# A graph-network kernel: edge tiles of 128 in passes of two over 12 nodes, fp32 rows in place of bf16 pieces

## The chip, the cores and the metric

The kernel runs on one core of one Trainium2 chip. The metric is the device time of one launch in microseconds, from the first to the last instruction with the launch around it. Three runs of the kernel before gave 3974.95, 3976.24 and 3977.01 us; the profiled execution is a fourth one.

## What is computed

3125 nodes of 128 features, 100,000 edges (`src`, `dst`, a type out of 16), sorted by `dst`. Cut to what matters here:

```python
x = layernorm(x + linear(layernorm(segment_sum(x[src], dst)) * gamma + beta))
h = x
for l in range(3):
    h_rel = segment_sum((h @ W_rel[l][etype])[src], dst) + h @ W_loop[l] + b_rel[l]
    z = (h @ W_gat[l]).reshape(n, 4, 32)
    el, er = (z * attn_l[l]).sum(-1), (z * attn_r[l]).sum(-1)
    e = leaky_relu(el[src] + er[dst], 0.2)
    ex = exp(e - segment_max(e, dst)[dst])
    h_gat = segment_sum(ex / segment_sum(ex, dst)[dst] * z[src], dst) + b_gat[l]
    hc = concat([h_rel, h_gat]) @ W_fuse + b_fuse
    if l == 0: hc = hc * sigmoid(concat([hc, mean(edge_weight)]) @ W_gate + b_gate)
    h = relu(hc)
out = layernorm(x + h)
```

## The kernel before, in words

**Prologue.** SyncE (SP) loads the three edge lists as 100 rows of 1000 (L243), then the weights and `x`. TensorE (PE) transposes the lists, so that tile t holds 125 consecutive edges, one on each partition. VectorE (DVE) finds how many nodes each group of tiles spans (L752 to L771); from that the number of rounds is worked out: a round covers, for each group, a window of W nodes counted from its first node.

**Dense stage** (first segment sum, 400 groups of 2 tiles, windows of 12 nodes). For each tile DVE makes two one-hot matrices (L936: `dst` window and high part of `src`, 300 columns; L937: low part of `src`, 128 columns), PE multiplies them into counts (`count_edges`), ScalarE (ACT) keeps those (L1176), PE multiplies the counts with `x` in three bf16 pieces (`feed`, 75 matmuls for a block of 40 groups), and GpSimd (POOL) adds a block's 40 results into `acc` (L368), one block behind.

**Three layers.** Each opens with rows of h (128 features and the 4 values `el`) being made: POOL stages chunks of 500 nodes (L439), PE turns them (`rows_product`), ACT copies them to `rows` twice, as fp32 and as the first bf16 piece (L1299, L1300), DVE takes the second and third piece (L1130 to L1134), and SP writes them to a table in DRAM, 324 floats a row (L282). There are slots for 5 chunks of the 7, so chunks 5 and 6 wait for the first writes. Then PE spreads `er` over all partitions (`spread_er`), which ACT copies to `er_b` (L1222).

The sweep over the edges follows: 40 rounds of a loop body called a super, each 5 passes of 4 tiles over a window of W=20 nodes. POOL gathers the source rows, one indirect DMA of 128 rows a tile (L424), into a ring of 20 tiles, when the pass that used the slots has ended; it also copies the next super's indices (L420). DVE works out the scores of each edge against all 20 nodes of the window and 4 heads (L977 to L993, 320 columns each), and a bf16 one-hot of type and node, 16x20 columns (L999). ACT takes the exponentials (L1235). PE does, for a tile, three bf16 matmuls of 320 columns (the pieces of the row against the one-hot), one fp32 matmul of 80 (the row against the weights) and one of 80 (ones against the weights, the denominators); then `project` multiplies the super's aggregates with `wrel_sb` and `wgat_sb`. ACT keeps aggregates and projections (L1197 to L1211), DVE adds them into `acc` at the windows' places (L831), a super later.

Each engine has one program written out by hand; order is set by that and by counting semaphores. A branch for widely spread `el` (`exact`) isn't taken in this profile: it has no row of L983's window loads (L303). A line of PE in the profile is mostly L464, since all matmuls go through the helper `mm`.

Of the kernel before, what the change touches and what calls it, by code (L numbers as in the profile page):

```python
# [6 lines left out]
I32 = mybir.dt.int32  # L7
BF16 = mybir.dt.bfloat16
# [13 lines left out]
TILES = E // P  # L22
KT = 4
PASSES = TILES // KT
NP = 5
TS = NP * KT
RING = (0, 1, 2, 0, 1)
SUPERS = PASSES // NP
W = 20
RC = R * W  # L30
HC = H * W
CH = 500
CHUNKS = -(-N // CH)
NPAD = CHUNKS * CH
CT = CH // P
CH2 = CT * D
PARTS = 3
SPLIT = D + H
ROW = SPLIT + PARTS * D // 2
SLOTS = TS // CT  # L40
LOOPED = (CHUNKS - 1) // 2 * 2
ER_EARLY = 3
LOOPED_ROWS = SLOTS // 2 * 2
SR = 100
SC = E // SR
SK = SC // P
HK = SK // 2
NR = -(-N // W)
HI = N // P
GT = 2  # L50
W0 = 12
GROUPS = TILES // GT
GB = 40
BLOCKS = GROUPS // GB
NB = GB * W0
RW0 = HI * W0
NR0 = -(-N // W0)
DEPTH = 4
FEEDS = HI * 3
BASES = 8  # L60
# [39 lines left out]
def build(nc, x, src, dst, etype, eweight, w0, b0, gamma, beta, wrel, brel, wloop, wgat,  # L100
          attnl, attnr, bgat, wfuse, bfuse, wgate, bgate, out, tables, x1_dram, most_dram):
    ctx = ExitStack()
    with ctx:
# [31 lines left out]
        wr_b = sb("wr_b", [128, H, P])  # L135

        dst_t = sb("dst_t", [P, TILES])
        ety_t = sb("ety_t", [P, TILES])
        src_t = sb("src_t", [P, TILES + TS], I32)
        gmin0 = sb("gmin0", [P, PASSES])  # L140
        gbase = sb("gbase", [P, PASSES])
        base_i = sb("base_i", [P, SUPERS, 8], I32)
        rounds_f = sb("rounds_f", [P, 4])
        rounds_i = sb("rounds_i", [P, 2], I32)
# [4 lines left out]
        el_all = sb("el_all", [P, CHUNKS * CT, H])  # L149
        gmx = sb("gmx", [P, H])  # L150

        idx = sb("idx", [128, 2, TS], I32)
        rows_all = sb("rows", [128, TS, ROW])
        rows = rows_all[0:P, :, :]
        var = sb("var", [P, 3, CHUNKS * CT])
        rows_b = rows[:, :, :].bitcast(BF16)
        rel = sb("rel", [P, 3, KT, RC], BF16)
        wts_all = sb("wts", [128, 3, KT, HC])
        wts = wts_all[0:P, :, :, :]
        agg_flat = sb("agg_flat", [128, 5 * CH])  # L160
        agg = agg_flat[:, 0:NP * (RC + HC)].rearrange("p (a c) -> p a c", a=NP)
        part = sb("part", [128, 3, NP * W])
        ld = sb("ld", [P, TILES])
        iota16 = sb("iota16", [P, RC], F16)
        far = sb("far", [P, TS, W])
        relkey = sb("relkey", [P, TILES])
        att = sb("att", [P, 2, KT, H, W])
        raw, score = att[:, 0, :, :, :], att[:, 1, :, :, :]
# [64 lines left out]

        block = ctx.enter_context(nc.Block())

        seq = lambda a: a.rearrange("(p n) -> p n", p=SR)
        col = lambda a: a.rearrange("(d a) -> d a", a=1)


# [1089 lines left out]
```

## Time and profile before

| | us |
|---|---|
| three runs, median | 3976.24 |
| profiled execution, its own time | 3982.1 |
| its span, first to last instruction | 3980.3 |
| prologue, up to the first one-hot of the dense stage | 65.9 |
| dense stage and what follows it, up to the first gather | 459.7 |
| first gather of layer 1 to last gather of layer 1 | 1052.3 |

Rows give the start in microseconds from the span's start, the time an operation took, engine, line, operation and operands. Behind them stands, in brackets, how long the engine was idle before and on whom it waited; "issue" is a wait for nothing that the profile shows. PE is matmuls, PEld weight loads, SPq and POOLq the queues' own instructions. The clock column is the granted TensorE clock as a share of 2.4 GHz, the DMA column the busy share of 16 DMA engines.

### The profile page before, as it was taken

To read this page: it belongs to the slowest core of one execution; us is meant where nothing else is said; L and a number is where in the kernel's file an instruction comes from. 1 tells how busy PE (TensorE), PEld (TensorE's weight loads), DVE (VectorE), ACT (ScalarE), POOL (GpSimd) and SP (SyncE) were. 2 spreads that over 40 slices of the span, in tenths; PEclk is the share of its full clock that TensorE was granted. 3 is DMA by queue.
4 is the path that set the end of the run, shared out by engine and by line. 5 is a ranking of instruction groups with operands and counts; after the bars stand their busy time and mean duration, and the time that the engine had idled before them with its cause. 6 is when DMAs were issued, how large, how long until landed. Compare 5 with 4: busy or idle time off the path is not lost.

```text
span 3980.3 us, 81107 instructions
## 1 busy us (share of the span) xinstructions
PE 3311.6 (83%) x23930; PEld 2612.6 (66%) x23930; DVE 2715.8 (68%) x8800; ACT 1005.9 (25%) x2567; POOL 2603.9 (65%) x2980
## 2 busy tenths in 40 slices
PE   4999288888889888588988888888688888888986
PEld 2444257777777777267777777776377777777774
DVE  7998556666666666566666666666666666666666
ACT  2554232222222222322222222221322222222222
POOL 1222357777777776177777777775377777777772
PEclk9999699999999999799999999998899999999998
DMA  2000044444444444144444444443244444444442
GB/s 55 2 1 1 32 118 127 125 126 125 126 126 125 125 126 112 45 119 127 125 126 126 125 127 125 126 127 99 81 126 126 126 126 126 126 126 126 127 125 69
DMA packets 136712, 423.93 MB, mean 107 GB/s; under 512 B 40346, under 2 KB 57632, under 8 KB 136368
## 3 DMA queue, kind: packets, MB, share of 16 engines
q0 software_dynamic: 115200, 398.28, 37.1%
q1 hardware_dynamic: 21424, 24.80, 2.0%
q14 instruction: 73, 0.60, 0.0%
q8 instruction: 15, 0.25, 0.0%
HBM read 407.39 MB, written 15.54 MB: 106 GB/s over the span
## 4 chain that ended last, share of the span: by engine, by line
POOL 30%; PE 28%; issue 19%; DVE 11%; DMA 8%; ACT 1%; DVEq 1%; POOLq 1%; ACTq 0%; SPq 0%
POOL rows L424 30%; PE banks L464 27%; DMA rows<-table,idx 6%; DMA table<-rows 2%; DVE rel L937 2%; DVE rel L936 2%; DVE att L991 1%; DVE rel L999 1%; DVE rows L1133 1%; DVE att L993 1%; ACT agg_flat L1197 1%; DVE mwin L983 0%; DVE mwin L985 0%; POOL idx L420 0%; POOL acc L368 0%
## 5 line engine op out<-in xcount | busy, mean ns | idle before, releaser
L424 POOL DMA_INDIRECT rows<-table,idx x2400 | 2417.3, 1007 | 822.9 <-issue 771.5
L464 PE MATMUL banks<-rel,rows 125*128 125x320 bf16 x7200 | 1241.3, 329 | 410.5 <-ACT agg_flat L1197 190.1
L464 PEld LDWEIGHTS banks<-rel,rows 125*128 125x128 bf16 x7200 | 721.7, 106 | 779.9 <-ACT agg_flat L1197 289.1
L977 DVE TENSOR_TENSOR att<-far,rows 125x320 f32<-125x320 f32 x600 | 295.4, 492 | 775.3 <-DMA rows<-table,idx 772.4
L1235 ACT ACTIVATE wts<-att 125x320 f32<-125x320 f32 x600 | 282.9, 472 | 1804.7 <-DVE att L993 1804.7
L464 PEld LDWEIGHTS banks<-wts,rows 125*128 125x128 f32 x4800 | 667.2, 210 | 33.0
L464 PE MATMUL banks<-wts,rows 125*128 125x80 f32 x4800 | 662.8, 285 | 0.0
L464 PE MATMUL banks<-wts,ones 125*128 125x80 f32 x4800 | 638.1, 276 | 0.0
L999 DVE TENSOR_SCALAR rel<-iota,relkey 125x320 bf16<-125x320 f16 x2400 | 593.1, 311 | 0.0
L464 PEld LDWEIGHTS banks<-wts,ones 125*128 125x128 f32 x4800 | 590.1, 194 | 0.0
L464 PE MATMUL banks<-agg_flat,wrel_sb 128*128 128x100 f32 x3936 | 461.8, 276 | 2.0 <-ACT agg_flat L1197 2.0
L464 PEld LDWEIGHTS banks<-agg_flat,wrel_sb 128*128 128x128 f32 x3936 | 449.4, 192 | 2.5 <-issue 2.5
L1197 ACT ACTIVATE agg_flat<-banks 128x400 f32<-128x400 f32 x606 | 303.4, 501 | 270.2 <-PE banks L464 255.8
L991 DVE SCALAR_TENSOR_TENSOR att<-att 125x320 f32<-125x320 f32 x600 | 295.3, 492 | 52.7
L984 DVE TENSOR_TENSOR att<-att,er_b 125x320 f32<-125x320 f32 x600 | 296.2, 494 | 20.9
L993 DVE TENSOR_TENSOR att<-att,mwin 125x320 f32<-125x320 f32 x600 | 295.4, 492 | 20.4
L368 POOL TENSOR_TENSOR acc<-acc,wts 128x12 f32 x400 | 86.2, 215 | 279.6 <-ACT wts L1166 181.6
L936 DVE TENSOR_SCALAR rel<-iota,relkey 125x300 bf16<-125x300 f16 x800 | 236.4, 296 | 13.0 <-PE banks L464 10.5
L464 PE MATMUL banks<-rel 125*128 125x300 bf16 x800 | 186.6, 318 | 40.9 <-DVE rel L937 38.0
L937 DVE TENSOR_SCALAR rel<-iota,acc 125x128 bf16<-125x128 f16 x800 | 201.2, 251 | 0.0
L831 DVE TENSOR_TENSOR acc<-acc,part 128x60 f32 x615 | 134.5, 219 | 95.0 <-ACT part L1211 30.4
L464 PEld LDWEIGHTS banks<-rel 125*128 125x128 bf16 x800 | 54.8, 100 | 186.5 <-DVE rel L937 171.1
(200 smaller groups left out, 1973.4 us busy)
## 6 DMA issues: line engine op xcount, KB each, us to landing
rows<-table,idx POOLq DMA_INDIRECT x2400
table<-rows SPq DMA_DIRECT2D x18, 632.8 KB
x_t<-h_t SPq DMA_DIRECT2D x1, 1750.0 KB, 5.7
er_b<-x_t SPq DMA_DIRECT2D x1, 1750.0 KB, 6.9
er_b<-in_x SPq DMA_DIRECT2D x1, 1562.5 KB
out_x<-er_b SPq DMA_DIRECT2D x2, 500.0 KB
out_x<-er_b SPq DMA_DIRECT2D x1, 562.5 KB
table<-rows SPq DMA_DIRECT2D x3, 158.2 KB
```

The source lines that it names most:

```text
L424: pool.indirect_dma_start(rows_all[:, t, 0:width], None, table[:, :], bass.IndirectOffsetOnAxis(ap=idx[:, b, t:t + 1], axis=0)).then_inc(g ...
L464: return nc.tensor.matmul(o, a, b, start=start, stop=stop)
L831: ins = v.tensor_tensor(a, a, part[:, 0:n3, i * W:(i + 1) * W], ALU.add)
L936: v.tensor_scalar(hot_hi[:, slot, :], iota16[:, 0:RW0], relkey[:, t], None, ALU.is_equal)
L937: ins = v.tensor_scalar(hot_lo[:, slot, :], iota16[:, 0:128], lo_t[:, t], None, ALU.is_equal)
L977: v.tensor_tensor(raw, spread(far[:, g0:g0 + KT, :], 2, H), spread(rows[:, g0:g0 + KT, D:D + H], 3, W), ALU.add)
L984: v.tensor_tensor(raw, raw, spread(er_w, 1, KT), ALU.add)
L991: lk(v.scalar_tensor_tensor(out=score_f, in0=raw_f, scalar=SLOPE, in1=raw_f, op0=ALU.mult, op1=ALU.max))
L993: v.tensor_tensor(score_f, score_f, spread(mwin[:, 1, :, :].rearrange("p h w -> p (h w)"), 1, KT), ALU.subtract).then_inc(S("scores_set"), 1)
L999: ins = v.tensor_scalar(rel[:, RING[i], t, :], iota16[:, :], relkey[:, bass.ds(sp_no * TS + (g0 + t), 1)], None, ALU.is_equal)
L1197: a_.activation(agg[:, i, :], bank[RING[i]][:, 0:RC + HC], ACT.Copy).then_inc(S("agg_kept"), 1)
L1235: a_.activation(wts[:, RING[i], :, :], score_f, ACT.Exp).then_inc(S("weights_set"), 1)
```

## The change

Tiles take 128 edges, so the lists are held as 98 rows of 1024: 97 full rows are one DMA, the last 672 edges another, and DVE fills the rest with a padding node first. There are 784 tiles in place of 800. A pass is 2 tiles over 12 nodes, a super 14 passes (28 tiles), a layer 28 supers; DVE works in batches of 4 tiles. The table row is 132 fp32 numbers; the bf16 pieces are gone, and with them the slots that chunks 5 and 6 waited for. Scores are per edge and head: once a super, DVE multiplies a node one-hot `hit` with the `er_b` windows (14 products of 96) and sums over the window; per batch it makes scores of 16 columns, four fp32 one-hots of 192 columns, and spreads the exponentials over the 12 nodes into `mov`, 240 columns a tile. PE does one fp32 matmul of 240 columns a tile; the denominators come in two halves a super. The next indices are copied by ACT. The dense stage uses the same tiles: 392 groups in 14 blocks, and one DVE instruction for the low one-hots of two tiles.

```diff
-KT = 4
-NP = 5
-W = 20
-ROW = SPLIT + PARTS * D // 2
+EP = 128
+SR = 98
+SC = 1024
+GT = 2
+NP = 14
+BT = 4
+W = 12
+ROW = SPLIT
...
+            sp.wait_ge(S("edges_padded"), 3)
             for i, a in enumerate((dst, etype, src)):
-                sp.dma_start(seq_i[i], seq(a)).then_inc(edges_loaded, 16)
+                sp.dma_start(seq_i[i][0:FULL, :], a[0:FULL * SC].rearrange("(p n) -> p n", p=FULL)
+                             ).then_inc(edges_loaded, 16)
+                sp.dma_start(seq_i[i][FULL:SR, 0:LAST], a[FULL * SC:E].rearrange("(p n) -> p n", p=1)
+                             ).then_inc(edges_loaded, 16)
...
-                                    if i == NP - 1:
-
-                                        nc.gpsimd.tensor_copy(idx[0:P, 1 - b, :], src_t[:, bass.ds((sp_no + 1) * TS, TS)]
-                                                              ).then_inc(S("idx_set"), 1)
-                                    for t in range(i * KT, (i + 1) * KT):
-
+                                    for t in range(i * GT, (i + 1) * GT):
                                         pool.indirect_dma_start(
-                                            rows_all[:, t, 0:width], None, table[:, :],
+                                            rows[:, t, 0:width], None, table[:, :],
                                             bass.IndirectOffsetOnAxis(ap=idx[:, b, t:t + 1], axis=0)
-                                        ).then_inc(gathered[i], 16)
+                                        ).then_inc(gathered[t // BT], 16)
...
+            def weight_sums(l, qa, half):
+
+                if half == 0:
+                    pe.wait_ge(S("den_kept"), qa + (l + 1))
+                for h in range(H):
+                    for t in range(GT):
+                        m = mm(bank[3][h * DH:(h + 1) * DH, half * HALF * W:(half + 1) * HALF * W], ones[:, 0:DH],
+                               mov[:, half * HALF:(half + 1) * HALF, t, RC + h * W:RC + (h + 1) * W],
+                               t == 0, t == GT - 1)
+                m.then_inc(S("halves_done"), 1)
...
+                            if i % 2 == 0:
+                                pe.wait_ge(S("movs_set"), qa * BATCHES + (i // 2 + 2))
+                            if i != 2:
+
+                                pe.wait_ge(S("agg_kept"), qa * NP + (2 * l + (i if i > 2 else i + 1)))
+                            for t in range(GT):
+                                m = mm(bank[RING[i]][:, 0:MC], rows[:, i * GT + t, 0:D], mov[:, i, t, :],
+                                       t == 0, t == GT - 1)
                             m.then_inc(S("passes_done"), 1)
-                            if i == 0:
-                                project(stage_no, qa)
+                            if i == 1:
+                                project(l, qa)
+                            if i % HALF == HALF - 1:
+                                weight_sums(l, qa, i // HALF)
...
+                        for k in range(BATCHES):
+                            b = slice(k * BT, (k + 1) * BT)
+                            lk = linker("score_steps", (qa * BATCHES + k) * 2)
+                            dve.wait_ge(gathered[k], (sp_no + 1) * (16 * BT))
+                            lk(v.tensor_tensor(score[:, b, :], rows[:, b, D:D + H], er_e[:, b, :], ALU.add))
+                            lk(v.scalar_tensor_tensor(out=score[:, b, :], in0=score[:, b, :], scalar=SLOPE,
+                                                      in1=score[:, b, :], op0=ALU.mult, op1=ALU.max))
+                            v.tensor_tensor(score[:, b, :], score[:, b, :], most_e[:, b, :], ALU.subtract
+                                            ).then_inc(S("scores_set"), 1)
+
+                            dve.wait_ge(S("halves_done"), qa * 2 + (1 if (k + 1) * BT <= TS // 2 else 2))
+                            for t in range(k * BT, (k + 1) * BT):
+                                v.tensor_scalar(mov[:, t // GT, t % GT, 0:RC], iota16[:, 0:RC],
+                                                relkey[:, bass.ds(sp_no * TS + t, 1)], None, ALU.is_equal)
+
+                            dve.wait_ge(S("exps_set"), qa * BATCHES + (k + 1))
+                            weights = mov[:, :, :, RC:MC].rearrange("p a t (h w) -> p (a t) h w", h=H)
+                            v.tensor_tensor(weights[:, b, :, :], spread(hit[:, b, :], 2, H), spread(ex[:, b, :], 3, W),
+                                            ALU.mult).then_inc(S("movs_set"), 1)
+                            if k == 3:
...
+                        exponent(0)
+                        keep_agg(NP - 2, qa)
+                        keep_agg(NP - 1, qa)
+
+                        a_.activation(idx[:, 1 - b, :], src_t[:, bass.ds((sp_no + 1) * TS, TS)], ACT.Copy
+                                      ).then_inc(S("idx_set"), 1)
+                        keep_den(qa, l)
                         exponent(1)
-                        keep_part(qa, stage_no)
-                        keep_agg(0, qa)
-                        exponent(2)
...
+                        keep_part(qa, l)
+                        for k in range(2, BATCHES):
+                            keep_agg(2 * k - 4, qa + 1)
+                            keep_agg(2 * k - 3, qa + 1)
+                            exponent(k)
...
-                        a_.activation(rows_b[:, slot, 2 * SPLIT:2 * SPLIT + D], pair[b][:, 0:tiles, 0:D], ACT.Copy)
-                        a_.activation(rows[:, slot, 0:SPLIT], pair[b][:, 0:tiles, 0:SPLIT], ACT.Copy
+                        a_.activation(rows[0:P, bass.ds(c * CT, tiles), :], pair[b][:, 0:tiles, 0:SPLIT], ACT.Copy
                                       ).then_inc(S("pair_kept"), 1)
```

POOL in the sweep of a layer, before: the gathers of a super's five passes (`DMA`, 4 tiles each), the waits between them, and the copy of the next super's indices ahead of the last four.

```order
L424 DMA rows<-table,idx 128x324 x4
L416 REGISTER_ALU
L424 DMA rows<-table,idx 128x324 x4
L416 REGISTER_ALU
L420 ISA
L420 COPY idx<-src_t 125x20
L424 DMA rows<-table,idx 128x324 x4
```

POOL at the same place in the changed kernel: the gathers stand in twos, of 132 numbers a row, up to the end of the super.

```order
L405 ISA
L414 ISA
L417 DMA rows<-table,idx 128x132 x2
L414 REGISTER_ALU
L417 DMA rows<-table,idx 128x132 x2
L414 REGISTER_ALU
```

The copy is gone from POOL, and there is a wait for every two gathers in place of every four.

PE at the start of a super before: one pass of 4 tiles, its projection, and the start of the next pass.

```order
L464 MATMUL banks<-rel,rows 128x320 x12
L640 REGISTER_ALU
L464 MATMUL banks<-wts,rows 128x80 x4
L646 REGISTER_ALU
L464 MATMUL banks<-wts,ones 128x80 x4
L464 MATMUL banks<-agg_flat,wrel_sb 128x100 x16
L464 MATMUL banks<-agg_flat,wgat_sb 32x100 x4
```

PE at the start of a super now: two passes of 2 tiles, then the projection of 14 windows.

```order
L457 MATMUL banks<-mov,rows 128x240 x2
L637 REGISTER_ALU
L457 MATMUL banks<-mov,rows 128x240 x2
L562 REGISTER_ALU
L457 MATMUL banks<-agg_flat,wrel_sb 128x168 x16
L457 MATMUL banks<-agg_flat,wgat_sb 32x168 x4
L634 REGISTER_ALU
```

20 matmuls for 4 tiles have become 4, and the projection stands behind the second pass, with 168 columns.

## Rows read from the trace of the kernel before

**Rows 1.** The page: span, and busy time of each engine with its instructions.
```profile
span 3980.3 us, 81107 instructions
PE 3311.6 (83%) x23930; PEld 2612.6 (66%) x23930; DVE 2715.8 (68%) x8800; ACT 1005.9 (25%) x2567; POOL 2603.9 (65%) x2980
```
**Rows 2.** The page, chain of work that ended last, by engine.
```profile
POOL 30%; PE 28%; issue 19%; DVE 11%; DMA 8%; ACT 1%; DVEq 1%; POOLq 1%; ACTq 0%; SPq 0%
```
**Rows 3.** Stretches: after the dense stage, layer 2: PE, PEld, DVE, ACT, POOL busy, clock, DMA, GB/s.
```profile
370.00:525.00 155.00, 78.93 (x321) 42.78 (x321) 70.32 (x131) 45.94 (x85) 39.43 (x99) 0.75 0.11 38
1705.00:2770.00 1065.00, 928.14 (x7240) 789.62 (x7240) 714.60 (x2284) 235.30 (x647) 811.92 (x838) 0.93 0.46 124
```
**Rows 4.** The gather's line: min/median/max ns and its first and last start.
```profile
L424 POOL DMA_INDIRECT rows<-table,idx x2400: 942/949/1659, 525.6 to 3905.5; - x185
```
**Rows 5.** Timeline: last gather of layer 1, first of layer 2.
```profile
1577.84 0.95 POOL L424 DMA_INDIRECT rows<-table,idx  x1 [0.30 <-issue]
...
1700.95 0.98 POOL L424 DMA_INDIRECT rows<-table,idx  x1 [36.43 <-issue]
```
**Rows 6.** Timeline inside layer 2: one gather alone, one beside DVE's additions, one beside its one-hots.
```profile
2107.98 0.95 POOL L424 DMA_INDIRECT rows<-table,idx  x1 [0.30 <-issue]
...
2109.23 1.12 POOL L424 DMA_INDIRECT rows<-table,idx  x1 [0.30 <-issue]
...
2109.81 0.49 DVE L991 SCALAR_TENSOR_TENSOR att<-att 125x320 f32<-125x320 f32 x1
...
2110.66 0.99 POOL L424 DMA_INDIRECT rows<-table,idx  x1 [0.30 <-issue]
2110.74 0.97 DVE L999 TENSOR_SCALAR rel<-iota,relkey 125x320 bf16<-125x320 f16 x4
```
**Rows 7.** Timeline, PE in a super: a pass's three kinds of matmul, the projection's two.
```profile
2106.62 1.80 PE L464 MATMUL banks<-rel,rows 125*128 125x320 bf16 x12 [1.62 <-ACT agg_flat L1197]
...
2108.26 1.01 PE L464 MATMUL banks<-wts,rows 125*128 125x80 f32 x8
...
2110.00 3.75 PE L464 MATMUL banks<-agg_flat,wrel_sb 128*128 128x100 f32 x32
...
2113.69 0.38 PE L464 MATMUL banks<-agg_flat,wgat_sb 128*32 128x100 f32 x8
```
**Rows 8.** Timeline, PE after the dense stage: four fp32 matmuls of 256 columns.
```profile
433.52 1.89 PE L464 MATMUL banks<-centre,agg_flat 128*125 128x256 f32 x8
```
**Rows 9.** Groups of instructions, DVE: busy, mean ns of one, idle before.
```profile
L977 DVE TENSOR_TENSOR att<-far,rows 125x320 f32<-125x320 f32 x600 | 295.4, 492 | 775.3 <-DMA rows<-table,idx 772.4
L831 DVE TENSOR_TENSOR acc<-acc,part 128x60 f32 x615 | 134.5, 219 | 95.0 <-ACT part L1211 30.4
```
**Rows 10.** Timeline between layers 1 and 2: the last rows kept, `er` spread, the test that POOL awaits.
```profile
1653.52 5.93 POOL L454 MEMSET acc<- 128x7000 f32 x1
...
1673.32 0.28 ACT L1299 ACTIVATE rows<-banks 125x128 bf16<-125x128 f32 x1 [12.77 <-DMA table<-rows]
...
1674.18 13.88 PE L464 MATMUL banks<-h_t,wr_b 128*125 x24 [19.29 <-issue]
...
1689.78 0.15 DVE L1031 TENSOR_SCALAR small<-small 125x1 int32<-125x1 f32 x1
```
**Rows 11.** Stretches in which tables are written, `x` is loaded, the output is written.
```profile
1680.00:1700.00 20.00, 19.32 (x44) 6.58 (x43) 5.25 (x15) 11.52 (x21) 0.00 (x0) 1.00 0.30 97
...
15.00:20.00 5.00, 3.62 (x16) 3.44 (x16) 3.89 (x7) 0.00 (x0) 0.00 (x0) 1.00 0.36 109
...
3970.00:3975.00 5.00, 0.00 (x0) 0.00 (x0) 0.00 (x0) 0.00 (x0) 0.00 (x0) 0.50 0.36 109
```
**Rows 12.** Timeline, prologue: DVE gets the edge lists.
```profile
10.38 1.86 DVE L728 CAST er_b<-er_b 100x1000 f32<-100x1000 int32 x3 [7.78 <-DMA er_b<-in_src]
```
**Rows 13.** Timeline, tail of the dense stage: last additions of a block, first DVE work after them.
```profile
420.60 0.21 POOL L368 TENSOR_TENSOR acc<-acc,wts 128x12 f32 x1 [0.18 <-POOL acc L368]
420.89 0.37 DVE L942 TENSOR_SCALAR acc<-acc 125x400 f32<-125x400 f32 x1 [39.68 <-POOLq L371]
```

More of the change, by code:

```diff
@@ L352, in add_sums @@
             def add_sums():
-                bases = [pool.alloc_register(f"sum_base{i}") for i in range(BASES)]
-                with pool.Fori(0, rounds0) as j:
+                bases = [pool.alloc_register(f"sum_base{i}") for i in range(NP)]
+                with pool.Fori(0, rounds) as j:
                     pool.wait_ge(S("bases0_set"), j + 1)
@@ L525, in dense_sums @@
             def dense_sums():
[L527 removed]
+                with pe.Fori(0, rounds) as j:
                     for k, b in blocks(pe):
@@ L714, in linker @@
                 return link
+            for i, pad in enumerate((N, 0, 0)):
+                v.memset(seq_i[i][PAD_ROW:SR, LAST:SC], pad).then_inc(S("edges_padded"), 1)
             link = linker("dve_prologue")
@@ L1122, in _ @@
                     k0 = stage_no * CHUNKS
-                    for c, tiles, b in chunks(dve, LOOPED_ROWS):
-                        slot = bass.ds((c if not isinstance(c, int) else c % SLOTS) * CT, tiles)
-                        full = rows[:, slot, 0:D]
-                        piece = [rows_b[:, slot, 2 * SPLIT + k * D:2 * SPLIT + (k + 1) * D] for k in range(PARTS)]
-                        left = rest[:, 0:tiles, :]
-                        lk = linker("piece_steps", (c + k0) * 2)
-                        dve.wait_ge(S("pair_kept"), c + (k0 + CHUNKS + 3))
-                        lk(v.tensor_tensor(left, full, piece[0], ALU.subtract))
-                        v.tensor_copy(el_all[:, bass.ds(c * CT, tiles), :], rows[:, slot, D:SPLIT]
-                                      ).then_inc(S("el_kept"), 1)
-                        lk(v.tensor_copy(piece[1], left))
-                        v.tensor_tensor(piece[2], left, piece[1], ALU.subtract).then_inc(S("table_rows"), 1)
-                        dve.wait_ge(S("table_rows"), c + (k0 + 1))
+                    for c, tiles, b in chunks(dve, LOOPED):
+                        dve.wait_ge(S("pair_kept"), c + (k0 + CHUNKS + 3))
+                        v.tensor_copy(el_all[:, bass.ds(c * CT, tiles), :], rows[0:P, bass.ds(c * CT, tiles), D:SPLIT]
+                                      ).then_inc(S("table_rows"), 1)
                 else:
```

527 lines of the change are left out of this document (233 added, 294 removed).

## The prediction

> **What bounds the kernel now.** I read the page first: of 3980.3 us PE is busy 83%, DVE 2715.8 us and POOL 2603.9 [rows 1]. That would make PE the bound, but the chain that ended last has POOL at 30%, "issue" at 19% and PE at 28% [rows 2], so I took the sweep apart. In layer 2's sweep PE is busy 928 of 1065 us at a clock of 0.93, POOL 812, DVE 715, and the DMA engines carry 124 GB/s at a share of 0.46 [rows 3]: nobody is full. The timeline shows who never rests: a gather of 0.95 us, 0.30 of "issue" ahead of it, the next gather [rows 6], 2400 times, 949 ns at the median [rows 4]. The first starts at 525.6 [rows 4] and the last of layer 1 at 1577.84 [rows 5]: 1052.3 us for 799 intervals, 1.317 us each, and 20 of them make a super of 26.3 us. DVE waits for gathers, 772.4 us ahead of L977 alone [rows 9]. **The sweep is bound by POOL: the number of gathers times their interval, whatever a gather brings.** Between two layers 123 us pass without a gather (1577.84 to 1700.95 [rows 5]), and what ends that is a chain through ACT, DMA, PE and DVE [rows 10].
>
> The interval is 1.25 us alone. Beside DVE's two-input additions the gather takes 1.12, beside its one-hots 0.99 [rows 6]; with the copy of the indices on POOL (an estimate of 0.4 us a super) this makes up the 1.317.
>
> **The change part by part.** All terms are against the profiled execution's own 3982.1 us, which is 5.9 above the median of the runs.
>
> *Gathers.* 784 a layer in place of 800. The interval loses the index copy (0.02 a gather, now ACT's). The two-input work of DVE doesn't vanish: 14 products of 96 columns a super and a batch's spread of 192 columns a tile stand where 20 tiles of 320-column passes stood, with 28 one-hots beside them. I take 1.30, between 1.25 (alone) and 1.36 (midway from 0.95 to 1.12 all the time, with 0.32 between). 783 x 1.30 = 1018 for 1052.3: **-34 a layer, -103.** A row of 528 bytes in place of 1296 I cost at nothing: DMA at 0.46 is no bound, and the interval is the issuing engine's. No row has another width, so the bounds are a gather of 0.85 (below) and one as now.
>
> *Start of a layer.* Chunks 5 and 6 waited for slots: ACT stood 12.77 us for the table's first writes and kept the last rows at 1673.32; the `er` spread of 13.88 us (24 matmuls) follows at 1674.18, then DVE's test at 1689.78, and POOL's first gather at 1700.95, 11 us later [rows 10, 5]. Without the wait, and without three pieces a chunk on DVE, I estimate the last rows at 1655.4, the spread over at 1670 and the test at 1671.7. The 11 us behind the test are then not waited for by the spread but by the table: it shrinks from 4.05 MB to 1.65 MB and at the 97 GB/s of [rows 11] is written in 17 us, by about 1670. First gather near 1673.7, **-27 a layer, -81**. DVE's copies of `el` can be held by POOL's memset, which ends at 1659.45 [rows 10]; that is hidden. What is late next is the copying of `er_b`, some 12 us after the gather starts, when only DVE waits for it, with a ring of 28 tiles ahead. If small rows write no faster than large ones by the row, little is won: -3 a layer, -9, is the other bound. The output goes in runs of 512 bytes at 109 GB/s [rows 11], as fast as the rest, so I stay near -81.
>
> *End of a layer.* The last gather is followed by a batch, a pass, the projection and the additions. A projection of 168 columns costs more than one of 100 (3.75 us for 16, 0.38 for 4 [rows 7]); by the 256-column matmuls, 1.89 for four fp32 [rows 8], or 0.47 each, 168 columns come to about 0.34, so 16 take 5.4. Fourteen additions of 219 ns [rows 9] take the place of five. **+3 a layer, +9.**
>
> *PE in the sweep.* A tile now costs one fp32 matmul of 240 columns, about 0.45 us by [rows 8], where 12 bf16 matmuls took 1.80, 4 of 80 columns took 1.01 and the denominators as much for every four tiles [rows 7]. A super of 28: 12.6 + 6.0 for the projection + 1.6 for the sums = 20.2 us, under POOL's 28 x 1.30 = 36.4. Costed at nothing; the cover is POOL's interval.
>
> *DVE in the sweep.* A super takes the `hit` and the 14 products (some 3.2 us), their sum over the window 1.6, seven batches of 2.3 to 2.5 (about 17), 14 additions with their registers 5.0 and 2 of waits: 29 us for 36.4. At nothing. The head of a super (5 us) and the additions are two lumps in which no slot is freed; the ring holds 28 gathers, so POOL doesn't see them as long as DVE's sum holds.
>
> *Dense stage.* 392 groups in place of 400, with the same 300 and 128 columns of one-hots a tile, the low ones of two tiles in one instruction; DVE stays at some 306 us (0.78 a group by my estimate, 0.76 before). Behind it the last block ends the stage: POOL's additions, the last at 420.60, release DVE's 420.89 after a wait of 39.68 [rows 13]. 28 in place of 40 at an estimate of 0.47 each are -5.6, and 75 feeds of 336 columns in place of 480 are -4.3. **-10.** This stretch runs at a clock of 0.75 with PE busy 78.93 of 155 us [rows 3].
>
> *Edge lists.* Before, 100 rows of 4 KB a list: DVE has them at 10.38 after an idle time of 7.78 [rows 12], so 1.2 MB came at 154 GB/s or more. Loads and writes with 125 partitions move 97 to 109 GB/s at a share of 0.30 to 0.36 of 16 engines [rows 11], which is 5 engines at about 20 GB/s; 154 is what 8 to 10 would give. The engine counts look like divisors of the partition count (5 of 125, 10 of 100). 97 is prime, so I take one engine: 3 x 397 KB at 20 to 22 GB/s, 54 to 60 us. The lists are there near 62 in place of 10.4, and everything of the prologue waits for them; PE's weight work that ran beside them gives 4 back. **+47**, bounds 0 (as before) and +57.
>
> The Trainium skill's page "DMA: Bandwidth & Descriptors", section "Why a DMA increments its semaphore by 16 and not by 1", says that a transfer is spread over the largest number of engines up to 16 that divides both sides' slowest dimension, 10 for 100 partitions and 1 for 127. The shares of the trace agree; by the rule the term is +47 with confidence, without it the sum would be -185.
>
> *Sum.* -103 - 81 + 9 - 10 + 47 = -138: 3844 against 3982.1, and **3838** against the median.
>
> **The rivals.**
>
> 1. *A gather costs less for a shorter row.* If 528 bytes bring it from 0.95 to 0.85, 0.1 x 2352 = -235: 3603. For it: no row excludes that part of 0.95 goes by bytes. Against: the minimum is 942 and the median 949 [rows 4] under changing DMA load, which a time set by bytes would not show.
>
> 2. *The edge lists come as fast as before* (the engine count isn't a divisor's): no +47, 3791. For it: only three partition counts are seen. Against: 125 partitions at a third of the engines.
>
> 3. *DVE's traffic stretches the gathers.* At 1.36 the interval takes 0.06 x 2352 = 141 back: 3979, no change. For it: 1.12 beside L991 [rows 6]. Against: beside one-hots it is 0.99.
>
> 4. *One-hots lock POOL out.* If a gather can't be issued while a one-hot runs, 28 of 0.2 us make a super 42 us: 84 x 5.6 = +470, 4308, slower. Against: in [rows 6] four one-hots ran 0.97 us beside a gather that took 0.99, not 1.9. The Trainium skill's page "SBUF — State Buffer", section "Who interferes with whom", has such a full lock for VectorE's two-port modes, which a one-hot may enter; the gather of 0.99 doesn't show it.
>
> 5. *PE becomes the bound at the low clock* (the other side). The 20.2 us a super are at the full clock; the matmuls of 240 fp32 columns in bursts of two leave PE 55% busy. At half the clock (1.2 GHz) they are 40.4, more than 36.4: 84 x 4.0 = +336, **4174**. For it: a PE busy 51% had a granted clock of 0.75 after the dense stage [rows 3]. Against: at a lower clock PE's share rises, and in the sweep it had 0.93. It decides from 38.0 us a super, where all that is won is lost (138 / 84 = 1.6).
>
> 6. *DVE becomes the bound*, at 38.5 us a super in place of 29 (small instructions with more fixed cost than I take, waits for ACT's exponentials within a batch): 84 x 2.1 = +176, 4014.
>
> A second round over the edges would double the sweep; the windows of 12 nodes hold every pass of 256 edges in these inputs (at most 10 nodes), so less than 0.01.
>
> **How the numbers follow.** Forecast 0.66; rival 1 0.09, rival 2 0.12, rival 3 0.04, rival 4 0.02, rival 5 0.04, rival 6 0.03. The forecast's own range is 3780 to 3915: the start of layers at its lower bound adds 72, an interval of 1.28 or 1.33 moves it by -47 or +71. With rival 2 at its low end (3791, less the same -47 and a shorter tail) and an interval of 1.34 at the high end the range is **3700 to 3930**; rival 1 for the most part, and 3 to 6, are left out, 0.2 together. A measurement of this kernel can tell about 0.2%, 8 us, from no change. Faster: the forecast, rivals 1 and 2 and half of 3, 0.89; same 0.02; slower 0.09.
>
> **What would show it.** In the profile after: the first 128 rows' consumer on DVE near 62 us in place of 10.38 (else rival 2); gathers 2352 with a median near 0.95 and 1018 us from the first to the last of a layer (0.85: rival 1; 1.36 an interval: rival 3; 42 us a super: rival 4); 99 us between the last gather of a layer and the first of the next in place of 123; POOL's idle time ahead of a gather "issue" and not DVE or PE. If it reads DVE or PE there, rival 5 or 6 is it: PE's clock tells which. The forecast is wrong if a super is over 38 us for any reason, or if the gap between layers stays above 115.

## The result and the profile after

The changed kernel takes 3836.28 us (median of 4, 3828.35 to 3845.54), the one before 3976.62: a ratio of 0.9643, 95% interval 0.9627 to 0.9658. The forecast was 3838. The sum behind it was less good than that: of its four blocks two missed by 28 and by 20 us, in opposite directions, and a third by 12. By the profiled executions (3828.35 against 3982.1, 153.8 less):

| term | forecast | measured |
|---|---|---|
| gathers, first to last of a layer, three layers | -103 | -130.8 |
| starts and ends of the layers | -81 + 9 | -67.1 |
| dense stage, first one-hot to the next DVE work behind it | -10 | +9.5 |
| prologue | +47 | +34.7 |
| sum | -138 | -153.7 |

The page of the changed kernel: span, busy times, chain by engine.

```profile
span 3826.6 us, 61909 instructions
PE 2496.8 (65%) x13358; PEld 1895.8 (50%) x13358; DVE 2270.4 (59%) x8888; ACT 812.6 (21%) x2626; POOL 2589.4 (68%) x2803
...
POOL 33%; PE 23%; DVE 15%; issue 15%; DMA 5%; DVEq 4%; POOLq 3%; ACT 1%; SPq 1%; ACTq 0%
```

PE lost 815 us of work [rows 1] and POOL 15. The sweep is still POOL's gathers: of their 750.7 us of idle time 707.4 are "issue", and the rest, put down to PE, is never more than 0.3 us at a time, the usual gap. So most of PE's 815 us had stood beside the gathers and is not in the time. Stretches of the changed kernel, in the prologue, while the table is written, and in layer 2 (columns as in [rows 3]):

```profile
5.00:35.00 30.00, 0.00 (x0) 0.00 (x0) 0.00 (x0) 0.00 (x0) 0.00 (x0) 1.00 0.06 26
...
1631.00:1652.00 21.00, 19.40 (x69) 10.13 (x67) 13.64 (x19) 12.25 (x21) 13.01 (x7) 0.95 0.29 67
1652.00:1655.00 3.00, 2.98 (x7) 1.06 (x7) 0.00 (x0) 1.85 (x4) 0.00 (x0) 1.00 0.36 80
...
1700.00:2640.00 940.00, 614.04 (x3348) 498.03 (x3346) 541.19 (x2302) 162.44 (x624) 717.27 (x731) 0.80 0.21 53
```

In the prologue one DMA engine of 16 (0.06) moves 26 GB/s while every engine is idle. In the sweep DMA traffic fell from 124 to 53 GB/s and PE's clock from 0.93 to 0.80, at 65% busy. Its gathers by line (min, median, max ns), and the timeline rows that answer to [rows 5], [rows 12] and [rows 13]:

```profile
L417 POOL DMA_INDIRECT rows<-table,idx x2352: 940/944/1887, 546.1 to 3749.2; - x196
```
```profile
49.83 1.90 DVE L724 CAST er_b<-er_b 98x1024 f32<-98x1024 int32 x3 [46.51 <-DMA er_b<-in_src]
...
465.04 0.57 DVE L847 TENSOR_SCALAR ld<-ld 128x784 f32<-128x784 f32 x1 [43.88 <-POOLq L369]
...
1555.23 0.94 POOL L417 DMA_INDIRECT rows<-table,idx  x1 [0.30 <-issue]
...
1650.94 0.15 DVE L1031 TENSOR_SCALAR small<-small 128x1 int32<-128x1 f32 x1
...
1657.96 1.13 POOL L417 DMA_INDIRECT rows<-table,idx  x1 [11.20 <-issue]
...
1808.92 2.45 DVE L956 TENSOR_TENSOR prod<-hit,er_b 128x96 f32<-128x96 f32 x14
1810.64 1.55 POOL L417 DMA_INDIRECT rows<-table,idx  x1 [0.30 <-issue]
1811.41 1.55 DVE L965 TENSOR_REDUCE er_e<-prod 128x112 f32<-128x1344 f32 x1
```

The median gather is the same as before with 2.5 times fewer bytes (944 for 949 ns), and the interval went from 1.317 to 1.288 us. Between the layers 102.7 us pass in place of 123.1. DVE's wait at the end of the dense stage got longer, 43.88 for 39.68. Once a super a gather takes 1.55 us: it begins in the products and ends 0.82 us after the last of them.

The dense stage shows a thing that was in no step of the forecast. GpSimd's additions in groups (busy, mean ns of one), from 100 to 385 us, of the kernel before and of the changed one, and two of the changed kernel's in the timeline:

```profile
L368 POOL TENSOR_TENSOR acc<-acc,wts 128x12 f32 x324 | 70.4, 217 | 259.7 <-ACT wts L1166 181.6 <-POOL acc L368 77.0 <-issue 1.1
```
```profile
L366 POOL TENSOR_TENSOR acc<-acc,agg_flat 128x12 f32 x258 | 164.3, 637 | 129.6 <-issue 86.6 <-POOL acc L366 43.0
```
```profile
330.52 0.57 POOL L366 TENSOR_TENSOR acc<-acc,agg_flat 128x12 f32 x1 [0.18 <-POOL acc L366]
331.27 0.58 POOL L366 TENSOR_TENSOR acc<-acc,agg_flat 128x12 f32 x1 [0.18 <-POOL acc L366]
```

Such an addition of 12 columns takes 0.57 us in place of 0.21, and they follow at 0.75 us, the period of DVE's groups: one addition for each two-operand one-hot (L919, new). The mean of 637 ns mixes three sorts. By the trace, 161 of the 258 additions took 0.5 to 0.6 us, 69 took 0.2 to 0.3 as before, and one took 10.46 us and one 32.99. The last one began while DVE made its one-hots without a pause, and ended when DVE had none left to make:

```profile
157.86 32.99 POOL L366 TENSOR_TENSOR acc<-acc,agg_flat 128x12 f32 x1 [1.58 <-issue]
...
190.30 0.48 DVE L919 TENSOR_TENSOR rows<-iota,acc 128x256 bf16<-128x256 f16 x1
...
191.02 0.21 POOL L366 TENSOR_TENSOR acc<-acc,agg_flat 128x12 f32 x1 [0.18 <-POOL acc L366]
```

POOL no longer waits for ACT (181.6 us of idle time before, none now): in this stage POOL has become the bound.

### The profile page after: what moved, and what is told of

The parts are those of the page before. It is cut to its first block, busy times and chain, and to the rows that moved or that the text cites. A ratio compares the mean times of both kernels' runs of the same rounds, so it can differ in the third digit from the quotient of the medians.

```text
span 3826.6 us, 61909 instructions
## 1 busy us (share of the span) xinstructions
PE 2496.8 (65%) x13358; PEld 1895.8 (50%) x13358; DVE 2270.4 (59%) x8888; ACT 812.6 (21%) x2626; POOL 2589.4 (68%) x2803
## 4 chain that ended last, share of the span: by engine, by line
POOL 33%; PE 23%; DVE 15%; issue 15%; DMA 5%; DVEq 4%; POOLq 3%; ACT 1%; SPq 1%; ACTq 0%
POOL rows L417 28%; PE banks L457 23%; POOL acc L366 5%; DMA rows<-table,idx 4%; DVE prod L956 2%; DVE mov L995 2%; DVE er_e L965 2%; DVEq L946 2%; DVE acc L820 2%; DVE mov L1000 1%; POOLq L362 1%; DVE score L987 1%; DMA er_b<-in_src 1%; DVE score L988 1%; DVE hit L952 1%
## 5 line engine op out<-in xcount | busy, mean ns | idle before, releaser
L417 POOL DMA_INDIRECT rows<-table,idx x2352 | 2313.1, 983 | 750.7 <-issue 707.4
L457 PE MATMUL banks<-mov,rows 128*128 128x240 f32 x4704 | 1446.2, 468 | 1056.7 <-DVE mov L1000 1054.0
L457 PEld LDWEIGHTS banks<-mov,rows 128*128 128x128 f32 x4704 | 1084.2, 243 | 1346.6 <-ACT agg_flat L1187 1182.1
L995 DVE TENSOR_SCALAR mov<-iota,relkey 128x192 f32<-128x192 f16 x2352 | 643.7, 334 | 4.9
L457 PE MATMUL banks<-agg_flat,wrel_sb 128*128 128x168 f32 x2784 | 461.6, 329 | 0.3 <-ACT agg_flat L1187 0.2
L1187 ACT ACTIVATE agg_flat<-banks 128x240 f32<-128x240 f32 x1182 | 396.7, 365 | 282.2 <-PE banks L457 276.6
L1000 DVE TENSOR_TENSOR mov<-hit,ex 128x192 f32<-128x192 f32 x588 | 205.1, 349 | 369.8 <-ACT ex L1226 369.8
L820 DVE TENSOR_TENSOR acc<-acc,part 128x36 f32 x1218 | 241.7, 198 | 177.9 <-ACT part L1197 22.5
L366 POOL TENSOR_TENSOR acc<-acc,agg_flat 128x12 f32 x392 | 206.0, 526 | 167.7 <-issue 100.2
L917 DVE TENSOR_SCALAR rows<-iota,relkey 128x300 bf16<-128x300 f16 x784 | 204.8, 315 | 24.3 <-PE banks L457 23.8
L956 DVE TENSOR_TENSOR prod<-hit,er_b 128x96 f32<-128x96 f32 x1176 | 207.7, 252 | 11.7
L919 DVE TENSOR_TENSOR rows<-iota,acc 128x256 bf16<-128x256 f16 x392 | 172.4, 440 | 0.0
L965 DVE TENSOR_REDUCE er_e<-prod 128x112 f32<-128x1344 f32 x84 | 130.5, 1553 | 2.9
L990 DVE TENSOR_TENSOR score<-score,most_e 128x16 f32<-128x16 f32 x588 | 103.4, 176 | 20.2
```

What stands on the lines that cost most here:

```text
L366: nc.gpsimd.tensor_tensor(at, at, part0[b][:, g * W:(g + 1) * W], ALU.add).then_inc(S("sum_added"), 1)
L417: pool.indirect_dma_start(rows[:, t, 0:width], None, table[:, :], bass.IndirectOffsetOnAxis(ap=idx[:, b, t:t + 1], axis=0)).then_inc(gathe ...
L457: return nc.tensor.matmul(o, a, b, start=start, stop=stop)
L820: ins = v.tensor_tensor(a, a, part[:, 0:n3, i * W:(i + 1) * W], ALU.add)
L917: v.tensor_scalar(hot_hi[:, slot + i, :], iota16[:, 0:RW0], relkey[:, bass.ds(k * (GB * GT) + (g * GT + i), 1)], None, ALU.is_equal)
L919: v.tensor_tensor(hot_lo[:, slot:slot + GT, :], spread(iota16[:, 0:128], 1, GT), spread(lo_t[:, bass.ds(k * (GB * GT) + g * GT, GT)], 2, 1 ...
```

## Experiments

All but two start from the changed kernel. Times are medians. The kernel before, run beside each group of experiments, had medians from 3976.62 to 3986.48 us, and each ratio is against the runs beside it; a difference to the changed kernel of under 10 us tells nothing. Kernels that keep its dense stage scatter by 10 us or so from run to run, and with its edge lists their first gather falls anywhere from 538.4 to 554.8 us in the profiles. Most of that goes with the long additions. In the eight profiles with this dense stage, the additions of over 0.9 us sum to 12.4 to 57.4 us; the loop, from the first one-hot to the start of the last pair, takes 305.7 us where that sum is least ("Table twice") and 330.1 where it is greatest (the next kernel).

**Lists in 96 rows and 1.**

```diff
-                sp.dma_start(seq_i[i][0:FULL, :], a[0:FULL * SC].rearrange("(p n) -> p n", p=FULL)
+                sp.dma_start(seq_i[i][0:96, :], a[0:96 * SC].rearrange("(p n) -> p n", p=96)
+                             ).then_inc(edges_loaded, 16)
+                sp.dma_start(seq_i[i][96:FULL, :], a[96 * SC:FULL * SC].rearrange("(p n) -> p n", p=1)
                              ).then_inc(edges_loaded, 16)
...
-                    dve.wait_ge(edges_loaded, 96)
+                    dve.wait_ge(edges_loaded, 144)
```

> The changed kernel, with the first 96 full rows of a list in one DMA, the 97th in one of its own, the last 672 edges as before. In the changed kernel the DMA share is 0.06 (one engine of 16, 26 to 27 GB/s) from 5 to 35 us, and VectorE has the lists at 49.83 us. Theory (97 rows go through one engine, 96 through many): the lists are there near 12 us, the first one-hot of the dense stage comes 34 to 38 us earlier, the whole time is 34 to 38 us lower, about 3800. Rival (the loads are slow because two DMAs a list are issued, or because of the short one): the lists are no earlier than 45 us and the time stays at 3836.

3793.79 us, ratio 0.9536 (0.9514 to 0.9558), 42 less. The same number of bytes, with more DMAs, is there at 9.09 us:

```profile
9.09 1.90 DVE L726 CAST er_b<-er_b 98x1024 f32<-98x1024 int32 x3 [5.77 <-DMA er_b<-in_src]
```

One row moved out of a DMA of 97 brings the lists 40.7 us earlier. That the number of DMAs or the short one made them slow is excluded.

**Low one-hots by tensor-scalar.**

```diff
-                            v.tensor_tensor(hot_lo[:, slot:slot + GT, :], spread(iota16[:, 0:128], 1, GT),
-                                            spread(lo_t[:, bass.ds(k * (GB * GT) + g * GT, GT)], 2, 128), ALU.is_equal
-                                            ).then_inc(S("hots_set"), 1)
+                            for i in range(GT):
+                                ins = v.tensor_scalar(hot_lo[:, slot + i, :], iota16[:, 0:128],
+                                                      lo_t[:, bass.ds(k * (GB * GT) + (g * GT + i), 1)], None, ALU.is_equal)
+                            ins.then_inc(S("hots_set"), 1)
```

(`lo_t` becomes fp32.)

> The changed kernel, with the dense stage's low one-hots made as before, by one tensor-scalar comparison a tile with an fp32 number, in place of one tensor-tensor comparison of 256 columns for two tiles. In the changed kernel GpSimd takes 22.9 us for a block's 28 additions while VectorE is at work (two-operand one-hots) and 14.2 us once it is idle, and 22.9 us is the block's whole period: GpSimd bounds the dense stage. Theory (the two-operand form holds up GpSimd's additions): a block's additions take 14 us beside VectorE too, two blocks and not three are added after the last one-hot (about -14 us), and the loop takes 392 x 0.76 to 0.79 us = 298 to 310 in place of 320.6; together 24 to 36 us less, 3800 to 3812. Rival (GpSimd's own loads of 14 places are the price, or PE): nothing changes by more than 5 us.

3793.47 us, ratio 0.954 (0.9525 to 0.9554), 43 less, more than expected. Its additions, 100 to 385 us, and DVE's wait behind the stage:

```profile
L366 POOL TENSOR_TENSOR acc<-acc,agg_flat 128x12 f32 x320 | 72.8, 227 | 220.5 <-issue 167.1 <-POOL acc L366 53.4
```
```profile
427.59 0.57 DVE L847 TENSOR_SCALAR ld<-ld 128x784 f32<-128x784 f32 x1 [29.10 <-POOLq L369]
```

The mean is 227 ns for 637, the longest addition of the whole stage takes under 0.8 us, and the wait is 29.10 us: 10.6 less than in the kernel before, which is the -10 that the forecast had for this wait. The loop takes 297.7 us (100.8 to 398.5) for 320.6: 0.76 a group, below the 0.78 forecast for DVE, where the changed kernel has 0.82. The two-operand form saves DVE an instruction and puts the first gather 38 us later (546.1 for 508.2).

**Both.**

> Both of the two edits in one kernel. If they are independent: 58 to 74 us less than the changed kernel, 3762 to 3778, which beats both kernels. If the dense stage is bound by something that the earlier lists move too (the weights' loads, for one), less than the sum.

3761.99 us, ratio 0.9461 (0.944 to 0.9481): 74 less than the changed kernel, within the 58 to 74 expected. The gains measured one by one add up to 85, so that the two are independent to within 11 us. In the profiles the first gather comes 40.2 us earlier than with the second edit alone (467.95 for 508.20), all that the lists give.

**Index copy on GpSimd** (the copy into the other half of `idx` ahead of the super's last two gathers, ACT's taken out).

> The changed kernel, with the copy of the next super's indices back on GpSimd, ahead of the last two gathers, and not on ScalarE. My prediction priced it at 0.02 us a gather, 0.4 to 0.56 us a super: 84 supers give +34 to +47 us, 3870 to 3883. Rival, from the idle times in the trace of before (40 a layer with 4.2 us over the usual 0.30 in all): 0.1 us a super, +9 us in all, most of it in the noise.

3831.45 us, ratio 0.9643 (0.9623 to 0.9663), no difference to the changed kernel. Its 28 longer gaps a layer hold 2.2 us more than 28 usual ones, 6.5 us in three layers. The forecast's 0.02 us a gather was four times too much: in the kernel before, the 120 longer gaps hold 12.1 us more, 0.005 a gather. A gap with the copy of 0.2 us in it is 0.38 us in place of 0.305.

**Short gathers in the kernel before.**

```diff
+                short = table.rearrange("n f -> (n f)")[0:N * SPLIT].rearrange("(n f) -> n f", f=SPLIT)
...
-                                            rows_all[:, t, 0:width], None, table[:, :],
+                                            rows_all[:, t, 0:SPLIT], None, short,
```

> The kernel before, with each gather of the sweep fetching 132 numbers an edge (528 bytes) in place of 324 (1296). What it leaves out: the gathered bf16 pieces (PE multiplies what is left in the tiles) and the right rows (the numbers come from the front of the table read as rows of 132). Everything else, the table's writing too, is as before. My prediction (a gather's time on GpSimd doesn't hang on its bytes): the gather stays at 0.94 to 0.95 us alone, the interval at 1.317, the time at 3976 within 10 us; the DMA share of the sweep falls from 0.46 to about 0.2. Rival 1 (a shorter row is a cheaper gather): 0.85 us, 240 us less, 3740.

3892.29 us, ratio 0.9766 (0.9749 to 0.9782), 94 less: neither theory. A lone gather is no cheaper, yet the interval falls to 1.280:

```profile
L425 POOL DMA_INDIRECT rows<-table,idx x2400: 940/945/1705, 525.9 to 3816.2; - x185
```

So I sorted the passes of 900 us (1750 to 2650) by the time from the start of the running gather to DVE's first addition of scores. The table, worked out from the traces, gives the mean duration of the next gather and the number of passes:

```
us into the gather     0.0        0.1        0.2        0.3        0.4         0.5        1.1       1.2
before (1296 bytes)    -          -          1.003 (21) 1.093 (20) 1.148 (107) 1.190 (23) -         -
short rows (528)       0.958 (67) 0.974 (39) 1.003 (25) -          1.012 (10)  -          1.193 (8) 1.119 (27)
```

At 0.2 they agree; at 0.4 the ten of the short rows took less. In the kernel before most passes sit at 0.4, since the landing of a pass's rows starts DVE. With short rows most sit at 0.0 to 0.2, some 0.35 us sooner, and there the next gather is held up least.

**Later scores, full rows** (kernel before).

```diff
                             dve.wait_ge(gathered[i], (sp_no + 1) * (16 * KT))
+                            v.tensor_reduce(waste[:, :], h_t[:, 0:780], AX, ALU.max)
```

> The kernel before, full rows, with one reduction of 780 numbers a partition on VectorE (about 0.85 us, its result unused) between the landing of a pass's rows and the scores. A gather that falls in VectorE's two-input additions took 1.1 to 1.24 us, and VectorE starts 0.4 to 0.5 us into a gather each time, since the landing of one gather sets it off; with short rows it starts 0.0 to 0.1 us into one, and the interval is 1.280 in place of 1.317. Theory (the short rows won their 0.037 by that shift, not by their bytes): with the shift alone, 0.4 + 0.85 or just at the start of the next gather, the interval falls to 1.27 to 1.29 although VectorE does 4.3 us a super more, 3890 to 3930. Rival (bytes): the interval stays at 1.317 or grows, 3976 or more.

4031.07 us, ratio 1.0124 (1.0108 to 1.0139), 49 us more: it missed. VectorE is now busy 84% of layer 2's sweep (67% before). 412 of its 600 passes begin without a wait (4 in the kernel before), so that its place in a gather drifts, and GpSimd at times waits for slots, up to 2.2 us. Sorted as above, with full rows (four of the places): 0.952 (17) at 0.0, 1.008 (14) at 0.2, 0.994 (37) at 0.5, 1.290 (47) at 1.1. At 0.0 and 0.2 full rows have the durations of short ones, which speaks for the place and against the bytes; at 0.5 they took less than in the kernel before, so that this sorting doesn't catch all of it. That the place decides is likely and not shown; it would take a run at a fixed shift with room on VectorE.

**Without the products.** This one sets `er_e` to zero in place of making products and sums.

> The changed kernel without the 14 products and their sum over the window on VectorE, once a super; it leaves the er part of the scores out (zero in its place). In the changed kernel one gather a super takes 1.55 us in place of 0.94, the one that lies over the end of the products and the start of the sum (8.9 of 17.7 us of all excess in 467 gathers). Theory (the two-operand products or the sum hold that gather up): no gather over 1.3 us is left in the sweep, the interval falls from 1.288 to 1.265 or less, 52 us less or more over the three layers, near 3784. Rival (the excess comes from what GpSimd does itself there, at the change of supers): the 1.55 stays.

3779.25 us, ratio 0.9493 (0.9471 to 0.9515), 57 less, interval 1.265: the 1.55 us gather is gone.

**Sum in four.** The reduction L965 as four of 28 outputs each.

> The changed kernel with the sum over the window (one reduction of 1344 numbers a partition, 1.55 us) as four of 336. If the long reduction itself holds the gather, its excess falls from 0.6 to a third or less and the time by up to 40 us; if it is the products ahead of it (two operands each), nothing changes: 3836 within 10 us, or some us more for the three added instructions, which no engine waits for.

3833.6 us, ratio 0.9621 (0.9605 to 0.9637): no difference. The gather still takes 1.55. The products hold it, not the sum.

**Six sums more.** Into a tile of its own, ahead of L965.

> The changed kernel with six more of the sums over the window a super (1.55 us each, into a tile that nobody reads): 9.3 us more of VectorE. My prediction put VectorE at 29 us of the 36.4 a super: 38.3 would bind it, (38.3 - 36.1) x 84 = +185 us, 4020 (rival 6's mechanism). By the trace of the changed kernel VectorE is busy 20.7 us of 36.1: 30 us, with room still, so the time rises by the gathers' excess alone: at most 0.6 us a sum, and near 0 if the reductions don't hold gathers up: 3836 to 3850.

4342.63 us, ratio 1.0904 (1.0883 to 1.0924), 506 more: both theories missed, the one from busy time by more. Reductions hold no gather up (252 gathers that lay within one took 0.944 us on the mean), but a super now takes 41.47 us with VectorE busy 69%. One super's chain in this kernel:

```profile
2011.64 3.56 PE L458 MATMUL banks<-mov,rows 128*128 128x240 f32 x8 [15.85 <-DVE mov L1003]
2015.00 5.24 PE L458 MATMUL banks<-agg_flat,wrel_sb 128*128 128x168 f32 x32
2020.16 0.49 PE L458 MATMUL banks<-agg_flat,wgat_sb 128*32 128x168 f32 x8
...
2020.72 0.45 ACT L1200 ACTIVATE part<-banks 128x336 f32<-128x336 f32 x1 [8.45 <-PE banks L458]
...
2021.83 0.36 DVE L1003 TENSOR_TENSOR mov<-hit,ex 128x192 f32<-128x192 f32 x1 [7.13 <-ACT ex L1229]
```

The third batch's exponentials stand on ACT behind the keeping of the projection, that stands behind two passes and the projection on PE (9.1 us, 2011.64 to 2020.72, at a mean clock of 0.74), and all of that begins with VectorE's first batch. The six sums are 6 x 1.55 = 9.3 us. So 41.47 - 9.3 = 32.2 us is my estimate of what this loop of three engines needs in the changed kernel, against the 36.1 of the gathers; at that kernel's clock of 0.80 PE's part may be shorter. Room was 3.9 us, where the busy times promise 15.

**Slots again.** ACT waits for the writes of chunks 0 and 1 before it keeps chunks 5 and 6.

> The changed kernel, in which ScalarE keeps chunks 5 and 6 of the rows only when the table's writes of chunks 0 and 1 have landed, as in the kernel before, although there is room now. Theory (the wait in the kernel before was long because a chunk was 648 KB): with chunks of 264 KB at about 80 GB/s the first writes land some 4 to 7 us after they are issued, the er spread starts at most 3 us later and the time rises by 0 to 9 us in all. Rival (the wait for slots as such was the price): +15 to 20 us a layer, 3885.

3823.9 us, ratio 0.96 (0.9586 to 0.9613), not above the changed kernel. The wait is back and is 2.41 us (12.77 before [rows 10]); between layers 1 and 2 there are 100.7 us. It was the length of the writes that made the slots dear.

```profile
1646.98 0.28 ACT L1290 ACTIVATE rows<-banks 125x132 f32<-125x132 f32 x1 [2.41 <-DMA table<-rows]
```

**Table twice.**

```diff
+                    sp.dma_start(spare[l][c * CH:c * CH + tiles * P, :].rearrange("(k p) f -> p k f", p=P),
+                                 rows[0:P, slot:slot + tiles, :]).then_inc(S("spare_written"), 16)
...
+                    pool.wait_ge(S("spare_written"), 16 * CHUNKS * stage_no)
```

> The changed kernel, with each chunk of rows written to a second place in DRAM first, so that 3.3 MB are written a layer in place of 1.65; GpSimd's first gather waits for both. In the changed kernel the table's last write is issued at 1652.2, the test on VectorE is done at 1651.1, the first gather starts at 1657.96. My prediction (the table's bytes set the first gather, at 80 to 100 GB/s): +17 to 20 us a layer, +50 to +60, 3886 to 3896. Rival (the chain over the er spread and the test sets it, the table is written beside it): at most +5 a layer, 3836 to 3851.

3872.84 us, ratio 0.9728 (0.9714 to 0.9741), 37 more, less than the 50 to 60 expected. The starts are close to what was expected: the two gaps between layers, 121.7 and 96.5 us, are 19.0 and 22.2 longer, and from the dense stage's last addition to the first gather pass 101.9 us for 81.2, 20.7 longer. The sum of 62 is cut by the dense stage, whose last addition ended 14.5 us earlier in this profile (450.5 for 465.0; its long additions sum to 12.4 us for 45.4). Table writes run at 80 GB/s:

```profile
1640.00:1660.00 20.00, 18.32 (x54) 7.82 (x55) 13.37 (x17) 12.43 (x22) 11.81 (x5) 1.00 0.38 86
1660.00:1678.00 18.00, 9.06 (x24) 3.43 (x23) 5.22 (x8) 6.13 (x13) 0.00 (x0) 0.87 0.35 78
```

1.65 MB more are 20 us more: in the changed kernel the bytes of the table set the first gather.

**Both corrections, products in halves.**

```diff
+                        for h2 in range(2):
+                            for i in range(h2 * HALF, (h2 + 1) * HALF):
+                                ins = picked(i, er_b[:, :, bass.ds(bases[i], W)])
+                            lk(ins)
+                            half = slice(h2 * HALF * GT * H, (h2 + 1) * HALF * GT * H)
+                            lk(v.tensor_reduce(by_edge(er_e)[:, half], windows[:, half, :], AX, ALU.add))
```

> Both corrections (lists in 96 and 1 rows, low one-hots by tensor-scalar) and one more: the 14 products and the sum over the window in two halves, products, sum, products, sum, so that a reduction, which held no gather up, stands between two shorter runs of products. Theory (a gather that begins in a run of products isn't done before 0.8 us after the run's end): the gather of 1.55 us falls to 1.1 or 1.2 on the mean or to 0.94 in some supers, 84 x 0.3 = 25 us less than with the two corrections alone: 3737, between 3727 and 3762. Rival (it is the sum of all two-input work that counts): 3762 as before, or a little more for the added wait.

3693.86 us, ratio 0.9278 (0.9264 to 0.9292): 142 less than the changed kernel, 68 less than with the two corrections, far more than expected. It beats both kernels, and the interval, 1.264, is that of the kernel without products:

```profile
1920.09 1.31 DVE L959 TENSOR_TENSOR prod<-hit,er_b 128x96 f32<-128x96 f32 x7
1921.44 0.85 DVE L970 TENSOR_REDUCE er_e<-prod 128x56 f32<-128x672 f32 x1
1922.42 1.31 DVE L959 TENSOR_TENSOR prod<-hit,er_b 128x96 f32<-128x96 f32 x7
```

A run of seven products (1.31 us) doesn't hold a gather as a run of fourteen (2.45 us) does, for 0.6 us (168 gathers that began in one took 0.961 on the mean). The traces tell in part why the price vanishes and isn't halved. In the nine kernels with runs of fourteen, gathers that began in the first 0.97 us of a run took 1.05 us at most; those from 1.03 us on all ended 0.82 us after the run, and between the two lie both kinds. A run of seven is over after 1.3 us. Only a gather that begins in its last 0.3 us could be held, to about 1.1 us (an estimate: 1.3 + 0.82 - 1.0). Why the first microsecond of a run is free, no run shows.

## Why the prediction was right, step by step

- **What bounds the sweep** was right. A gather has kept its 0.94 us with fewer bytes, and POOL's idle time is "issue" still.
- **The gathers' interval** was mis-sized: 1.30 forecast, 1.288 measured, 28 us in all. The reasons were partly wrong. The index copy was worth 0.005, not 0.02 a gather. What fell is how long DVE holds a gather up: the mean gather is 0.984 us for 1.007, its minimum the same. I had costed the short row at nothing; it does nothing to a lone gather, but in the kernel before it takes 0.037 off the interval, most likely by the landing's effect on DVE's place. How much of that is in the changed kernel, whose DVE work is another, no run shows. Rival 1 was wrong in its mechanism and had a share of the truth in its result.
- **Starts of layers** were right in mechanism, -74 for -81: 23.6 for layer 1, and gaps shorter by 20.4 and 25.7 in spite of ends longer by 2. The test on VectorE was forecast 2 us ahead of the first gather, with the table done just then; it is 7.0 us ahead (1650.94 to 1657.96), since the table is written at 67 to 80 GB/s and not at the 97 that I took. Bytes, not slots, set this start in the changed kernel, as "Slots again" and "Table twice" show.
- **Ends of layers**: +2.0 after layer 1 and +2.6 after layer 3, for +3.
- **The dense stage** is the step that failed: +9.5 for -10. I wrote "DVE stays at some 306 us" and took the merged low one-hots for a saving of one instruction. They read two operands, and POOL's additions, 217 ns on the mean before, wait for them: 0.57 us for most, and tens of us for one or two a run. I weighed that contention in the sweep, as rivals 3 and 4, and did not look at POOL's other work, where such contention costs more. The Trainium skill's page "SBUF — State Buffer", section "Who interferes with whom", says that a VectorE instruction with two SBUF inputs contends with a GpSimd instruction that reads SBUF; 0.57 against 0.21 us agrees. The same section of the Trainium skill infers that `tensor_tensor`, which is such an instruction, doesn't stall descriptor generation. The 1.55 us gather, gone without the products and unmoved by the split sum, differs, and the measurement decides.
- **The edge lists** were right in mechanism and 12 us too dear: one engine moves 26 GB/s, not 20 to 22. The Trainium skill's page "DMA: Bandwidth & Descriptors", section "Why a DMA increments its semaphore by 16 and not by 1", takes the largest number of engines up to 16 that divides the rows, and for 97 that is one; the share of 0.06 agrees.
- **PE and DVE in the sweep** hid as said, but DVE's margin (29 us of 36.4) was argued from busy times. The loop needs some 32.2 us by the estimate above. Rival 6's mechanism stood 3.9 us away and not 7. PE, at 23.6 us of a super at a clock of 0.80 (20.2 forecast at full clock), stayed under 36.1, so rival 5 did not decide.

The number of the forecast was hit because -28 (gathers) and -12 (lists) stood against +20 (dense stage) and +5 (starts and ends). That they cancelled so far was luck, and the +20 itself moves by some 10 us with the long additions of a run; in all 16 us more were won between the two profiled executions than the 138 forecast. Of these, 8 are what the profiled run of the changed kernel lies under its median, 6 what that of the kernel before lies above its own, and 2 are the miss.

## What to carry to other kernels

An engine's small work on the side belongs in the sum of every edit on an engine that it contends with: here the price of a saved VectorE instruction was GpSimd's, in another stage. Count the rows of a DMA: one row too many for a common divisor brought three loads of 0.4 MB 41 us later. And read room from the loop that a buffer closes over several engines, not from busy shares.

## What the hardware showed that I had not expected

- Beside VectorE's one-hots with two operands, GpSimd did one addition of 12 columns per one-hot, each 0.57 us in place of 0.21. When VectorE made them without a pause, single additions could take far longer: 32.99 us for one, which ended when VectorE had stopped, and 44.92 in the kernel with the split sum.
- A gather that began 1.7 us into a run of 14 two-input products ended 0.82 us after their last (1.55 us long), and one in the kernel with six more sums took 2.29; of those that began in a run of seven, with a sum between, none took over 1.05.
- In the kernel before, 107 of 171 passes began 0.4 us into a gather, and the next gather took 1.15 us; behind the 47 that began at 1.1 in the kernel with later scores it took 1.29, behind those at 0.0 0.95. A landing starts VectorE, so the same meeting recurs every pass.
